# A gated delta-rule layer with a mixture of experts: decay differences in 512 columns, TensorE products from the start, the matrix N negated, and a new order of steps

## The chip, the cores and the metric

One Trainium2 chip, 8 cores. Four sequences of 256 tokens are cut into 8 blocks of 128 tokens, one per core; nothing is exchanged between cores. A core has five engines that run at once, each through its own instructions in order: TensorE (PE in the tables; PEld is its weight loading), VectorE (DVE), ScalarE (ACT), GpSimd (POOL) and SyncE (SP), which issues the DMAs. They wait for one another on semaphores. The metric is the device time of the slowest core, in microseconds.

## The reference, cut to what matters

```python
x = x + layernorm(attention(layernorm(x)))
x = x + layernorm(mixture(layernorm(x)))        # 2 shared and 32 routed experts, 6 chosen

# attention: 16 key heads, 32 value heads, chunks of the sequence
qkvz, ba = x @ W_qkvz.T, x @ W_ba.T
q, k, v  = silu(causal_conv4(q, k, v));  q, k = rmsnorm(q), rmsnorm(k)
beta = sigmoid(b);  g = cumsum(-exp(A_log) * softplus(a + dt_bias))
decay = where(tril, exp(g[:, None] - g[None, :]), 0)
M = where(stril, (k * beta) @ k.T * decay, 0)
T = inverse(I + M)                              # unit lower triangular
v_new = T @ (v * beta) - T @ (k * beta * exp(g)) @ state
out = (q * exp(g)) @ state + (q @ k.T * decay) @ v_new
state = state * exp(g_last) + (k * exp(g_last - g)).T @ v_new
h = norm_w * rmsnorm(out) * silu(z);  attention = h @ W_out.T
```

## The kernel before, in words

**Tiling.** A core works on up to 256 tokens in two chunks of 128 (the second is its own). The 16 key heads are taken as 8 pairs; a pair has two halves (one key head and two value heads each), so a pair's inverse is 8 matrices of 128x128: 2 halves, 2 value heads, 2 chunks.

**A pair's steps.** `fill` (L568) projects k, q, v0, v1, z in fp32 into one of two PSUM banks; ScalarE copies the last conv tap out (`evict`, L847), VectorE adds the three other taps (L1091), ScalarE applies SiLU. GpSimd squares the keys (`sq`), TensorE sums them (`kn`), ScalarE takes the root, GpSimd scales (`norm`). `kk` makes the key products; VectorE masks them (`mask`, L1113). `cap` on GpSimd (L1346) makes min(g_row - g_col, 0) in the tile `ex`, four instructions per half with a per-partition column each; ScalarE takes the exponential, VectorE multiplies it into `nt` (L1121), ScalarE casts this to the fp16 matrix `n16`, GpSimd keeps the rest in `nl16`. For pair 0, `cap` runs on VectorE from rows that TensorE makes.

**The inverse** is built up by doubling, seven levels: TensorE products `x_` and `w_`, VectorE predicated copies into `t16` and `u16` (`t_` L1127, `u_` L1137), ScalarE copies into `x16` with a factor of -1 (`xe`). At level 0, `w_` (L624) takes -I times N for both: eight products of 64 columns, and one of 512 columns that puts the odd columns of -N into WT_BANK, from where `u_` copies them. Then come the guess and correction steps (`y0` to `vn`), the outputs (`o`), and the gated norm and output projection (`sqr`, `hsum`, `hz`, `ss`, `ln`, `rex`, `ht`, `proj`).

**What sets the order.** The table PLACES gives each step of each pair a place from 1 to 1054. Every engine runs its own part of each step in that order, and so do SP's loads. Nothing is rearranged at run time: a waiting instruction holds all that is behind it on its engine. Places named `warmh` and `warm` are products on TensorE that compute nothing used.

**The start.** SP issues the loads in a row: x, the identity, the weights of k, the gate weights `wba`, the row `dta` (dt_bias and A_log, sent to all partitions), the taps `cw`, the weights of q, the masks and triangles `cst`, the weights of v, and so on. VectorE and ScalarE normalise x, TensorE transposes it (L529), ScalarE copies it out as `xT` (L817). The gate products (L539) wait for xT and for both gate loads together (`s_gatew` at 32).

**The end.** After the last pair come two layer norms, the router, the experts' first products (L780) and second products (L796).

Of the kernel before, what the change touches and what calls it, by code (L numbers as in the profile page):

```python
# [59 lines left out]
WARM_NORMS = 32  # L60
# [26 lines left out]
    ("evict", "kn"): (34, 133, 278, 356, 497, 628, 761, 887), ("qsq", 0): (35, 153, 342, 475, 736, 768, 889, 991),  # L87
    ("warmh", 9): (36,), ("tap2", "v0"): (37, 100, 220, 296, 454, 597, 714, 852),
    ("tap3", "v0"): (39, 102, 224, 300, 459, 600, 718, 859), ("nexp", 0): (40, 139, 282, 364, 510, 642, 772, 898),
    ("cap", 1): (41, 77, 119, 305, 379, 496, 627, 780), ("fill", "v1"): (42, 95, 214, 292, 446, 592, 723, 851),  # L90
# [1391 lines left out]
```

## Time and profile before

| | us |
|---|---|
| Median of 3 runs (311.18 to 312.21) | 311.23 |
| The profiled execution | 312.3 |
| Its span, slowest core (core 6) | 310.5 |
| Spans of the eight cores | 307.0 to 310.5 |
| PE busy, of the span of core 6 | 277.2 (89%) |
| DVE, ACT, POOL busy | 207.6, 192.2, 149.7 |

The profile is one execution; the pages and views are of core 6 where nothing else is said. A busy share is an average over stages: what ends the waits in one stage says what that stage is bound by. The granted clock is TensorE's: 1.00 is 2.4 GHz and 0.50 is 1.2 GHz.

### The profile page before, as it was taken

What the parts mean: (1) busy time and instruction counts of PE and PEld (TensorE: products, weight loads), DVE (VectorE), ACT (ScalarE), POOL (GpSimd) and SP (SyncE); (2) the same over time, 40 slices, a digit from 0 to 9 for tenths busy, and PEclk for the clock granted to TensorE, in tenths of its full rate; (3) what the DMA queues carried; (4) which work ended last, traced back from release to release, by engine and by line L of the source; (5) the groups of instructions that cost most, each with busy time, mean ns of one, the idle gap of its engine ahead of it and who ended that gap; (6) DMA issues with size and microseconds to landing.
All of it is one profiled execution on the core that took longest, in us unless ns stands there. A gap on an engine that the chain in (4) does not pass through costs nothing. (4 is left out here: it accounts for less than half of the span.)

```text
span 310.5 us, 7234 instructions; the slowest of 8 cores (307.0 to 310.5 us)
## 1 busy us (share of the span) xinstructions
PE 277.2 (89%) x2709; PEld 232.4 (75%) x2709; DVE 207.6 (67%) x460; ACT 192.2 (62%) x350; POOL 149.7 (48%) x172
## 2 busy tenths in 40 slices
PE   1798769889999999999999989999898789999994
PEld 0677557767887887878878778797686467999882
DVE  2277971599987799789878787897754223434702
ACT  2268787764887887969986996788543461322000
POOL 1235983267079927986864785556390410000000
PEclk9999987999999999999999999999999999999999
DMA  4957011675104661527192090703007980061000
GB/s 120 316 173 211 4 69 50 256 227 184 34 13 150 250 170 36 204 103 184 41 341 83 17 348 13 253 2 99 7 2 223 332 310 2 2 263 43 2 0 17
DMA packets 12298, 40.01 MB, mean 129 GB/s; under 512 B 2404, under 2 KB 7016, under 8 KB 10728
## 3 DMA queue, kind: packets, MB, share of 16 engines
q1 hardware_dynamic: 12264, 39.55, 38.7%
q8 instruction: 22, 0.36, 0.4%
q14 instruction: 12, 0.10, 0.1%
HBM read 39.36 MB, written 0.18 MB: 127 GB/s over the span
## 5 line engine op out<-in xcount | busy, mean ns | idle before, releaser
L568 PE MATMUL fill<-xT,wt 128*128 128x256 f32 (+2 forms) x384 | 78.4, 348 | 2.0 <-DVE sil L1091 1.4
L568 PEld LDWEIGHTS fill<-xT,wt 128*128 128x128 f32 x384 | 60.9, 200 | 9.1 <-DVE sil L1091 2.4
L1091 DVE SCALAR_TENSOR_TENSOR sil<-fill,cw,sil 128x255 f32<-128x255 f32 (+1 forms) x144 | 58.7, 472 | 5.1 <-ACT sil L847 5.1
L1135 DVE CAST_PREDICATED t<-levm,x_bank 128x512 f16<-128x512 uint8 x48 | 34.0, 708 | 23.4 <-PE x_bank L644 22.0
L1359 POOL TENSOR_SCALAR ex<-grow,za 128x128 f32<-128x128 f32 x56 | 39.5, 720 | 0.7 <-DVE nt L1121 0.7
L1146 DVE CAST_PREDICATED u<-levm,wt_bank 128x512 f16<-128x512 uint8 x48 | 33.7, 703 | 2.1 <-PE wt_bank L651 1.3
L954 ACT ACTIVATE x<-x_bank 128x512 f16<-128x512 f32 x40 | 23.8, 594 | 17.2 <-PE x_bank L621 16.8
L847 ACT ACTIVATE sil<-fill,cw 128x256 f32<-128x256 f32 x48 | 20.4, 472 | 9.8 <-PE fill L568 9.7
L1402 POOL TENSOR_TENSOR hsq<-hsq,qsq 128x512 f32<-128x512 f32 x8 | 10.2, 1274 | 31.2 <-ACT hsq L976 31.2
L621 PEld LDWEIGHTS x_bank<-t,n 128*128 128x128 f16 x384 | 16.8, 98 | 10.1 <-DVE t L1135 6.8
L621 PE MATMUL x_bank<-t,n 128*128 128x64 f16 x384 | 19.5, 194 | 3.1 <-DVE t L1135 2.8
L1395 POOL TENSOR_TENSOR qx<-cross,exb 128x512 f32<-128x512 f32 x16 | 20.3, 1280 | 2.7 <-ACT cross L937 2.3
L644 PEld LDWEIGHTS x_bank<-x,u 128*128 128x128 f16 x320 | 13.7, 97 | 10.3 <-ACT x L954 6.7
L1343 POOL TENSOR_TENSOR nl<-nt,n 128x512 f16<-128x512 f32 x16 | 18.5, 1158 | 4.7 <-ACT n L942 4.7
L651 PE MATMUL wt_bank<-u,x 128*128 128x64 f16 (+1 forms) x384 | 19.5, 194 | 0.7 <-ACT x L956 0.7
L806 ACT ACT_TABLE_LOAD x14 | 18.0, 1283 | 1.0 <-PEq L1474 0.7
L644 PE MATMUL x_bank<-x,u 128*128 128x64 f16 x320 | 16.0, 193 | 2.4 <-ACT x L954 2.2
L994 ACT ACTIVATE lnv<-mv,bias 128x1 f32<-128x1 f32 x3 | 0.9, 297 | 28.0 <-DVE mv L1210 28.0
L739 PE MATMUL products<-wo,hz 128*128 128x256 f32 x64 | 16.7, 391 | 1.4 <-DVE hz L1184 1.4
L651 PEld LDWEIGHTS wt_bank<-u,x 128*128 128x128 f16 (+1 forms) x384 | 14.8, 100 | 2.4 <-ACT x L956 1.4
L1388 POOL TENSOR_TENSOR at<-kqm,ex 128x512 f32<-128x512 f32 x8 | 11.2, 1394 | 11.1 <-DVE kqm L1113 6.7
L1157 DVE TENSOR_TENSOR rr<-vtok,r_bank 128x512 f16<-128x512 f32 x16 | 10.9, 682 | 7.5 <-PE r_bank L680 7.5
(199 smaller groups left out, 635.0 us busy)
## 6 DMA issues: line engine op xcount, KB each, us to landing
wt<-wqkvz SPq DMA_DIRECT2D x7, 1536.0 KB, 9.0
w1s<-w SPq DMA_DIRECT2D x7, 768.0 KB, 10.4
wo<-wout SPq DMA_DIRECT2D x8, 512.0 KB, 6.7
grow<-rowsc SPq DMA_DIRECT2D x7, 512.0 KB, 5.0
wt<-w SPq DMA_DIRECT2D x1, 3072.0 KB, 14.8
t<-eye SPq DMA_DIRECT2D x12, 128.0 KB, 2.5
u<-eye SPq DMA_DIRECT2D x12, 128.0 KB, 2.7
sil<-w SPq DMA_DIRECT2D x1, 1536.0 KB, 19.3
```

The costliest lines, as they stand in the source:

```text
L568: mm = nc.tensor.matmul(dst[:, at_col:at_col + TOK - first], w[:, c, s, kt], xT[:, kt, first:TOK], start=(kt == 0), stop=(kt == KT - 1))
L621: mm = nc.tensor.matmul(X_BANK[:, m * 64:(m + 1) * 64], N[:, m], r, start=True, stop=True)
L644: mm = nc.tensor.matmul(X_BANK[:, m * 64:(m + 1) * 64], Ut[:, m], halves(X, n)[:, m, :, 0], start=True, stop=True)
L651: mm = nc.tensor.matmul(o, l, r, start=True, stop=True)
L847: ins = nc.scalar.activation(sil[:, p % 2, s, SIL[k]], src, ACT.Copy, scale=c)
L954: ins = nc.scalar.mul(halves(x16[:], n)[:, :, :, 0], packed(X_BANK, n), -1.0)
L1091: nc.vector.scalar_tensor_tensor(out=dst, in0=src, scalar=c, in1=dst, op0=ALU.mult, op1=ALU.add).then_inc(s_tap, 1)
L1135: nc.vector.copy_predicated(halves(t16[:, p % 2], n)[:, :, :, 0], by4(2 * n, n), packed(X_BANK, n)).then_inc(s_tup, 1)
L1146: nc.vector.copy_predicated(halves(Ut, n)[:, :, :, 1], by4(2 * n + 1, n), packed(WT_BANK, n)).then_inc(s_uup, 1)
L1343: nc.gpsimd.tensor_tensor(nl16[:, p % 2, these], nt[:, s].rearrange("p v c i -> p (v c) i"), n16[:, p % 2, these], ALU.subtract).then_inc( ...
L1359: ins = nc.gpsimd.tensor_scalar(ex[:, p % 2, s, v, c], grow[:, p % 2, s, v, c], za[:, c, h:h + 1], 0.0, ALU.subtract, ALU.min)
L1395: nc.gpsimd.tensor_tensor(qx[:, p % RING, s], cross[:, p % 2, s].unsqueeze(1).to_broadcast([P, 2, 2, P]), exb[:, p % 2, s].unsqueeze(2).to ...
```

## The change

Seven edits, and a new table of places:

1. `cap` on GpSimd: per half pair one subtraction of 512 columns (row minus a column that is broadcast) and, behind a semaphore of its own, one minimum with 0 of 512 columns, instead of four instructions of 128 columns.
2. TensorE runs 13 products of 512 columns on the zeroed tile `x16` ahead of the transposes. VectorE zeroes `x16` as its first instruction; GpSimd did before.
3. The loads `wba` and `dta` go ahead of the weights of k. The gate products wait for `wba` alone; ScalarE waits for `dta`.
4. The constants load in two parts: the triangles early, the three masks later.
5. The masks are negative, so N and `n16` hold -N. The factor -1 falls away in `xe`, comes in at `cross`, turns subtractions into additions in `rr` and `r1h`, and the norm weight is negated once by GpSimd.
6. At level 0, `w_` has no 512-column product; `u_` copies the odd columns straight from `n16`.
7. `WARM_NORMS` 36 instead of 32, and four more such products ahead of the router's.

```diff
-    ("gate", 0): (1,), ("fill", "k"): (2, 53, 169, 237, 393, 529, 667, 786), ("gate", 1): (3,),
+    ("gate", 0): (1,), ("fill", "k"): (2, 53, 169, 237, 395, 530, 667, 787),
...
-WARM_NORMS = 32
+WARM_NORMS = 36
+WARM_FIRST = 13
+WARM_GAP = 4
...
-    c32[:, 1] = t < j
+    c32[:, 1] = -1.0 * (t < j)
...
             sp.dma_start(cst[:, 0], c32[:, 0]).then_inc(s_ident, 16)
+            sp.dma_start(wba_sb[:], wba.rearrange("(k p) n -> p k n", p=P)).then_inc(s_gatew, 16)
+            sp.dma_start(dta_sb[:], dta.partition_broadcast(P)).then_inc(s_dta, 16)
             first_weights(COL["k"], COL["k"] + 1).then_inc(s_wt_k, 16)
-            sp.dma_start(wba_sb[:], wba.rearrange("(k p) n -> p k n", p=P)).then_inc(s_gatew, 16)
-            sp.dma_start(dta_sb[:], dta.partition_broadcast(P)).then_inc(s_gatew, 16)
...
-            sp.dma_start(cst[:, 1:5], c32[:, 1:5]).then_inc(s_cst, 16)
+            sp.dma_start(cst[:, 4:6], c32[:, 4:6]).then_inc(s_cst, 16)
...
+            sp.dma_start(cst[:, 1:4], c32[:, 1:4]).then_inc(s_masks, 16)
...
+            pe.wait_ge(s_x16, 1)
+            for _ in range(WARM_FIRST):
+                nc.tensor.matmul(Y_BANK[:, :], x16[:, 0], x16[:, 0:4].rearrange("p m i -> p (m i)"), start=True, stop=True)
+
             pe.wait_ge(s_ident, 16)
             pe.wait_ge(s_gd, GD_LN)
...
-                    pe.wait_ge(s_gatew, 32)
+                    pe.wait_ge(s_gatew, 16)
...
-                        nc.tensor.matmul(X_BANK[:, m * 64:(m + 1) * 64], N[:, m], halves(eye[:], 0)[:, 0, :, 0], start=True, stop=True)
-                    nc.tensor.matmul(packed(WT_BANK, 0), eye[:, 0], halves(N, 0)[:, :, :, 1], start=True, stop=True).then_inc(s_wlm, 1)
+                        mm = nc.tensor.matmul(X_BANK[:, m * 64:(m + 1) * 64], N[:, m], halves(eye[:], 0)[:, 1, :, 0], start=True, stop=True)
+                    mm.then_inc(s_wlm, 1)
...
+            idle_products(WT_BANK, WARM_GAP)
             pe.wait_ge(s_ea, EA_XT)
...
-                nc.scalar.copy(cross[:, p % 2, s].rearrange("p a i -> p (a i)"), KQ_BANK[:, P:3 * P]).then_inc(s_cross, 1)
+                nc.scalar.mul(cross[:, p % 2, s].rearrange("p a i -> p (a i)"), KQ_BANK[:, P:3 * P], -1.0).then_inc(s_cross, 1)
...
-                    ins = nc.scalar.mul(halves(x16[:], n)[:, :, :, 0], packed(X_BANK, n), -1.0)
+                    ins = nc.scalar.copy(halves(x16[:], n)[:, :, :, 0], packed(X_BANK, n))
...
+            nc.vector.memset(x16[:], 0.0).then_inc(s_x16, 1)
             dve.wait_ge(s_x, 16)
...
                 if n == 0:
-                    need(dve, s_wlm, p, 6, 1)
+                    need(dve, s_n16, p, 2, 2)
...
+                    nc.vector.copy_predicated(halves(Ut, 0)[:, :, :, 1], by4(1, 0), halves(n16[:, p % 2], 0)[:, :, :, 1]).then_inc(s_uup, 1)
+                    return
...
-                                        R_BANK[:, :], ALU.subtract).then_inc(s_r, 1)
+                                        R_BANK[:, :], ALU.add).then_inc(s_r, 1)
...
+                    nc.gpsimd.tensor_scalar(nw_sb[:], nw_sb[:], -1.0, None, ALU.mult).then_inc(s_nwn, 1)
...
-                for n in range(4):
-                    v, c = n // 2, n % 2
-                    h = 4 * p + 2 * s + v
-                    ins = nc.gpsimd.tensor_scalar(ex[:, p % 2, s, v, c], grow[:, p % 2, s, v, c], za[:, c, h:h + 1], 0.0,
-                                                  ALU.subtract, ALU.min)
-                ins.then_inc(s_cap, 1)
+                h = 4 * p + 2 * s
+                row = grow[:, p % 2, s]
+                col = za[:, :, h:h + 2].rearrange("p c v -> p v c").unsqueeze(3).to_broadcast([P, 2, 2, P])
+                nc.gpsimd.tensor_tensor(ex[:, p % 2, s], row, col, ALU.subtract).then_inc(s_rc, 1)
+                pool.wait_ge(s_rc, 2 * p + s - 1)
+                part = ex[:, p % 2, s].rearrange("p v c i -> p (v c i)")
+                nc.gpsimd.tensor_scalar(part, part, 0.0, None, ALU.min).then_inc(s_cap, 1)
```

The order on **TensorE at the start**, before (`fill0` holds k, `fill1` q, the rows of 128x64 are the gate products, L547 to L554 make the sums of g):

```order
L529 MATMUL x_bank<-cst,xn 128x128 x4
L539 MATMUL products<-wba_sb,xT 128x64 x4
L568 MATMUL fill0<-xT,wt 128x256 x4
L568 MATMUL fill1<-xT,wt 128x132 x2
L547 MATMUL wt_bank<-cst,scal 64x128
L548 MATMUL products<-scal,cst 128x64
L549 MATMUL y_bank<-scal,cst 128x64
L554 MATMUL x_bank<-cst,scal 128x128 x4
```

and of the change:

```order
L531 MATMUL y_bank<-x16 128x512 x13
L537 MATMUL x_bank<-cst,xn 128x128 x4
L547 MATMUL products<-wba_sb,xT 128x64 x4
L576 MATMUL fill0<-xT,wt 128x256 x4
L555 MATMUL wt_bank<-cst,scal 64x128
L556 MATMUL products<-scal,cst 128x64
L557 MATMUL y_bank<-scal,cst 128x64
L562 MATMUL x_bank<-cst,scal 128x128 x4
```

Thirteen products stand ahead of the transposes, and the first half of q has left its place ahead of the sums of g.

**VectorE where pair 1 begins its inverse**, before (`qraw` is a tap of q of the next pair, `u` and `t` are level 0):

```order
L1148 CAST u<-wt_bank 64x8x64
L1091 SCALAR_TENSOR_TENSOR sil<-fill,cw,sil 128x253 x2
L1091 SCALAR_TENSOR_TENSOR qraw<-fill,cw,qraw 128x128 x4
L1146 COPY_PREDICATED u<-levm,wt_bank 128x512
L1135 COPY_PREDICATED t<-levm,x_bank 128x512
L1091 SCALAR_TENSOR_TENSOR qraw<-fill,cw,qraw 128x128 x2
```

and of the change:

```order
L1162 CAST u<-wt_bank 64x8x64
L1101 SCALAR_TENSOR_TENSOR sil<-fill,cw,sil 128x253 x2
L1154 COPY_PREDICATED u<-levm,n 128x512
L1101 SCALAR_TENSOR_TENSOR qraw<-fill,cw,qraw 128x128 x2
L1145 COPY_PREDICATED t<-levm,x_bank 128x512
L1101 SCALAR_TENSOR_TENSOR qraw<-fill,cw,qraw 128x128 x4
```

Level 0 of u reads `n` in SBUF instead of a PSUM bank, and it and t stand ahead of more of the taps.

**TensorE at the end of the last pair**, before (L725 is the square sum of pair 6, L667 the second guess of pair 7, L698 what its first chunk hands on):

```order
L718 MATMUL products<-qx,v0s 128x128
L745 MATMUL wt_bank<-eye 128x256 x4
L698 MATMUL r_bank<-v0s,qx 128x128 x4
L725 MATMUL products<-hsq,ones 128x512
L667 MATMUL y_bank<-r1h,u16 128x128 x4
L677 MATMUL r_bank<-y0,eye 128x512
```

and of the change:

```order
L726 MATMUL products<-qx,v0s 128x128
L753 MATMUL wt_bank<-eye 128x256 x4
L706 MATMUL r_bank<-v0s,qx 128x128 x4
L675 MATMUL y_bank<-r1h,u16 128x128 x4
L733 MATMUL products<-hsq,ones 128x512
L685 MATMUL r_bank<-y0,eye 128x512
```

The guess now stands ahead of the square sum.

## Rows read from the trace of the kernel before

**Rows 1.** Spans and mean granted TensorE clock of three cores

```profile
core 3: 307.0 us, clock 0.997
...
core 5: 308.5 us, clock 0.997
core 6: 310.5 us, clock 0.988
```

**Rows 2.** Windows, core 6: stretch, length, busy time (instructions) per engine, clock, DMA

```profile
6.00:16.00 10.00, 7.38 (x25) 6.08 (x25) 2.16 (x9) 2.29 (x7) 2.02 (x2) 1.00 0.89 278
...
42.00:54.00 12.00, 9.63 (x85) 8.06 (x82) 4.88 (x10) 9.30 (x15) 6.29 (x9) 0.72 0.17 62
60.00:234.00 174.00, 166.96 (x1923) 139.33 (x1921) 146.82 (x294) 134.27 (x237) 115.31 (x125) 1.00 0.38 123
```

**Rows 3.** Timeline of PE, core 6: start, duration, instruction, [idle before <- releaser]

```profile
9.71 1.94 PE L539 MATMUL products<-wba_sb,xT 128*128 128x64 f32 x8 [2.07 <-DMA dta_sb<-dta]
11.44 4.61 PE L568 MATMUL fill<-xT,wt 128*128 128x256 f32 x12
...
25.04 1.99 PE L568 MATMUL fill<-xT,wt 128*128 128x256 f32 x8 [1.17 <-DVE sil L1091]
```

**Rows 4.** Timeline of PE's weight loading, core 6, one form at three times

```profile
9.68 1.78 PEld L539 LDWEIGHTS products<-wba_sb,xT 128*128 128x128 f32 x8 [2.44 <-issue]
...
16.91 0.97 PEld L554 LDWEIGHTS x_bank<-cst,scal 128*128 128x128 f32 x8
...
47.44 3.27 PEld L568 LDWEIGHTS fill<-xT,wt 128*128 128x128 f32 x16 [0.23 <-ACT vtok L883]
```

**Rows 5.** Timeline of ACT, core 6

```profile
7.67 0.59 ACT L817 COPY xT<-x_bank 128x512 f32<-128x512 f32 x1 [2.12 <-PE x_bank L529]
...
15.27 0.84 ACT L847 ACTIVATE sil<-fill,cw 128x256 f32<-128x256 f32 x2 [2.26 <-PE fill L568]
```

**Rows 6.** Timeline of ACT, the first eviction of keys, cores 3 and 5

```profile
14.35 0.84 ACT L847 ACTIVATE sil<-fill,cw 128x256 f32<-128x256 f32 x2 [2.26 <-PE fill L568]
...
15.55 0.47 ACT L847 ACTIVATE sil<-fill,cw 128x256 f32<-128x256 f32 x1 [2.26 <-PE fill L568]
```

**Rows 7.** Timeline of SP, and DMA issues: count, KB each, median us to landing

```profile
1.75 0.42 SPq L358 DMA_DIRECT2D wt<-wqkvz  x1
...
wt<-wqkvz SPq DMA_DIRECT2D x2, 256.0 KB, 5.8
...
cst<-c SPq DMA_DIRECT2D x1, 256.0 KB, 7.5
```

**Rows 8.** Groups by line: busy us, mean ns | idle before, releasers

```profile
L1359 POOL TENSOR_SCALAR ex<-grow,za 128x128 f32<-128x128 f32 x56 | 39.5, 720 | 0.7 <-DVE nt L1121 0.7
...
L1388 POOL TENSOR_TENSOR at<-kqm,ex 128x512 f32<-128x512 f32 x8 | 11.2, 1394 | 11.1 <-DVE kqm L1113 6.7 <-PE products L718 4.1 <-issue 0.3
...
L1266 DVE TENSOR_SCALAR vn<-vn 128x384 f32<-128x384 f32 x1 | 0.3, 349 | 0.0
```

**Rows 9.** PE: line 637 (ns min/median/max, first and last start), and a 512-column product's timeline

```profile
L637 PE MATMUL x_bank<-eye,n x64: 189/192/203, 34.6 to 220.4; 128*128 128x64 f16 x64
...
234.62 0.39 PE L677 MATMUL r_bank<-y,eye 128*128 128x512 f16 x1
234.85 0.22 PE L680 MATMUL r_bank<-y,n 128*128 128x128 f16 x1
```

**Rows 10.** Line 1121 of VectorE (ns min/median/max), one of its long executions, and GpSimd beside it

```profile
L1121 DVE TENSOR_TENSOR nt<-ex,kqm x16: 682/693/2000, 28.8 to 218.3; 128x512 f32<-128x512 f32 x16
...
63.12 1.27 POOL L1388 TENSOR_TENSOR at<-kqm,ex 128x512 f32<-128x512 f32 x1 [6.68 <-DVE kqm L1113]
...
63.49 1.45 DVE L1121 TENSOR_TENSOR nt<-ex,kqm 128x512 f32<-128x512 f32 x1
```

**Rows 11.** Timelines of DVE and PE at the end of the last pair

```profile
243.59 0.69 DVE L1164 TENSOR_TENSOR r1h<-vtok,r_bank 128x512 f16<-128x512 f32 x1 [0.65 <-PE r_bank L698]
...
244.59 0.39 PE L667 MATMUL y_bank<-r1h,u 128*128 128x128 f16 x4
```

More of the change, by code:

```diff
@@ L80 @@
-    ("cap", 0): (19, 66, 99, 183, 358, 450, 581, 758), ("evict", "q"): (20, 72, 192, 262, 431, 572, 692, 823),
[6 rows of a table removed]
[L87 to L90, printed above, removed]
@@ L106 @@
-    ("warmh", 6): (101,), ("fill", "vt0"): (104, 123, 353, 378, 504, 638, 762, 894),
[34 rows of a table removed]
-    ("owts", 0): (320, 568, 634, 750, 885, 986, 987, 988), ("acc", 0): (324, 492, 635, 774, 886, 1000, 1048, 1053),
-    ("warm", 0): (1011,), ("warm", 1): (1016,), ("warm", 4): (1032,), ("warm", 3): (1037,), ("warm", 2): (1039,),
-    ("warm", 6): (1044,), ("warm", 7): (1052,), ("warm", 5): (1054,),
+    ("gate", 0): (1,), ("fill", "k"): (2, 53, 169, 237, 395, 530, 667, 787),
+    ("fill2", "k"): (3, 56, 174, 244, 410, 543, 673, 792), ("gate", 1): (4,),
@@ new lines @@
+    ("evict", "k"): (5, 62, 180, 248, 416, 551, 681, 795), ("gate", 2): (6,),
[3 rows of a table added]
+    ("gate", 3): (13,), ("fill", "q"): (14, 67, 179, 253, 424, 561, 685, 805), ("warmh", 2): (15,),
+    ("siluk", 0): (16, 82, 200, 305, 473, 584, 716, 858), ("fill", "v0"): (17, 81, 199, 281, 432, 575, 696, 828),
+    ("cap", 0): (18, 71, 99, 185, 358, 447, 580, 758), ("sq", 0): (19, 115, 203, 330, 488, 589, 720, 862), ("warmh", 9): (20,),
[6 rows of a table added]
+    ("siluq", 0): (34, 130, 226, 327, 494, 618, 751, 865), ("evict", "kn"): (35, 133, 278, 356, 496, 628, 761, 888),
@@ new lines @@
+    ("qsq", 0): (36, 151, 341, 472, 734, 765, 883, 982), ("tap2", "v0"): (37, 100, 220, 296, 454, 597, 714, 857),
+    ("tap3", "v0"): (39, 101, 224, 300, 459, 600, 717, 860), ("cap", 1): (40, 79, 105, 304, 375, 500, 626, 783),
+    ("fill", "v1"): (41, 95, 214, 292, 446, 593, 722, 853), ("nexp", 0): (42, 138, 282, 364, 510, 641, 773, 898),
+    ("norm", 0): (43, 142, 285, 371, 514, 645, 777, 901), ("fill2", "v1"): (44, 98, 221, 303, 451, 596, 729, 856),
+    ("exb", 0): (45, 106, 152, 391, 406, 566, 815, 935), ("norm", 1): (46, 148, 287, 385, 517, 648, 780, 905),
@@ new lines @@
+    ("exp", 0): (47, 96, 266, 383, 420, 513, 644, 902), ("kk", 0): (48, 146, 299, 386, 518, 649, 781, 906),
+    ("evict", "v1"): (49, 102, 228, 310, 456, 603, 733, 867), ("warmh", 3): (50,),
[5 rows of a table added]
+    ("warmh", 5): (64,), ("mask", 1): (69, 175, 333, 411, 544, 668, 809, 927), ("warmh", 0): (70,),
[5 rows of a table added]
+    ("fill", "vt0"): (103, 122, 353, 379, 504, 638, 762, 894), ("warmh", 6): (107,),
[12 rows of a table added]
+    ("evict", "z"): (149, 171, 343, 489, 623, 743, 881, 1035), ("warmh", 8): (150,),
[21 rows of a table added]
+    ("owts", 0): (320, 556, 634, 750, 886, 987, 988, 989), ("acc", 0): (324, 491, 635, 774, 887, 1000, 1048, 1054),
@@ L144 @@
+    ("warm", 0): (1011,), ("warm", 1): (1016,), ("warm", 3): (1036,), ("warm", 2): (1038,), ("warm", 6): (1043,),
+    ("warm", 4): (1046,), ("warm", 5): (1049,), ("warm", 7): (1053,),
 }
@@ L156, in shape_constants @@
     t, j = i[:, None], i[None, :]
-    c32 = np.zeros((P, 5, P), np.float32)
+    c32 = np.zeros((P, 6, P), np.float32)
     c32[:, 0] = t == j
-    c32[:, 1] = t < j
-    c32[:, 2] = t < j
-    c32[:, 3] = t <= j
-    c32[:, 4] = t > j
+    c32[:, 1] = -1.0 * (t < j)
+    c32[:, 2] = -1.0 * (t < j)
+    c32[:, 3] = -1.0 * (t <= j)
+    c32[:, 4] = t <= j
+    c32[:, 5] = t > j
     eye16 = np.broadcast_to(np.eye(P, dtype=np.float16)[:, None], (P, 5, P)).copy()
@@ L188, in build @@
             ctx.enter_context(nc.psum_tensor(n, [P, 512], F32)) for n in ("x_bank", "wt_bank", "y_bank", "r_bank"))
-        cst = sb("cst", [P, 5, P])
+        cst = sb("cst", [P, 6, P])
         ones_sb = sb("ones", [P, P])
         ones = ones_sb[:]
-        ident, upper, below = cst[:, 0], cst[:, 3], cst[:, 4]
+        ident, upper, below = cst[:, 0], cst[:, 4], cst[:, 5]
         mask3 = cst[:, 1:4].rearrange("p a i -> p (a i)")
@@ L676, in product @@
                 guess = y0[:].rearrange("p n d -> p (n d)")
-                nc.tensor.matmul(R_BANK[:, :], eye[:, 1], guess, start=(c == 0), stop=False, skip_group_check=True)
+                nc.tensor.matmul(R_BANK[:, :], eye[:, 0], guess, start=(c == 0), stop=False, skip_group_check=True)
                 for n in range(4):
@@ L820, in gate @@
                 if k == 0:
-                    act.wait_ge(s_gatew, 32)
+                    act.wait_ge(s_dta, 16)
                     nc.scalar.activation(alog_sb, alog_sb, ACT.Exp).then_inc(s_ga, 1)
@@ L949, in xe @@
                     if p == 0:
-                        act.wait_ge(s_bias, 4)
+                        act.wait_ge(s_x16, 1)
                 else:
@@ L953, in xe @@
                 if n < 6:
-                    ins = nc.scalar.mul(halves(x16[:], n)[:, :, :, 0], packed(X_BANK, n), -1.0)
+                    ins = nc.scalar.copy(halves(x16[:], n)[:, :, :, 0], packed(X_BANK, n))
                 else:
-                    ins = nc.scalar.mul(x16[:, :, 0:64], X_BANK[:, :].rearrange("p (m c) -> p m c", c=64), -1.0)
+                    ins = nc.scalar.copy(x16[:, :, 0:64], X_BANK[:, :].rearrange("p (m c) -> p m c", c=64))
                 ins.then_inc(s_xev, 1)
@@ L1109, in mask @@
                 if p == 0:
-                    dve.wait_ge(s_cst, 16)
+                    dve.wait_ge(s_masks, 16)
                 need(dve, s_at, p - 2, 1, 1)
@@ L1170, in gated_outputs @@
                 if p == 0:
-                    dve.wait_ge(s_nw, 16)
+                    dve.wait_ge(s_nwn, 1)
                 need(dve, s_op, p - 2, 1, 1)
@@ L1308, in _ @@
                 nc.gpsimd.memset(bias[:, n:n + 1], value).then_inc(s_bias, 1)
-            nc.gpsimd.memset(x16[:], 0.0).then_inc(s_bias, 1)
             nc.gpsimd.memset(ones, 1.0).then_inc(s_bias, 1)
             def first_identities(p, which):
+                if p == 2 and which == 0:
+                    pool.wait_ge(s_nw, 16)
+                    nc.gpsimd.tensor_scalar(nw_sb[:], nw_sb[:], -1.0, None, ALU.mult).then_inc(s_nwn, 1)
                 if p >= 2:
```

23 lines of the change are left out of this document (8 added, 15 removed), and 105 rows, old and new, of the table PLACES.

## The prediction

> **What bounds the kernel now.** I read the spans and clocks of the cores first, then busy time by stretch, then the timelines of the stretches in which an engine waits. From 60 to 234 us TensorE is busy 166.96 of 174 us, 96%, VectorE 146.82, ScalarE 134.27, GpSimd 115.31 [rows 2]: the long middle is bound by TensorE, and all that reaches it earlier leaves it earlier. Ahead of the middle lies a ramp in which TensorE is slow or waits. At 9.71 the gate products start, 2.07 us idle behind the load of `dta` [rows 3], although xT was there at 7.67 + 0.59 = 8.26 [rows 5]. From there TensorE works at half its speed: eight weight loads of the gate products take 1.78 us where eight of the same form take 0.97 at 16.91 [rows 4]. The granted clock of that stretch reads 1.00 [rows 2], but the spacing of 1.78 / 8 = 0.22 us is that of the stretch from 47.44 (3.27 / 16 = 0.20 us) [rows 4] and lies in 42 to 54 us, whose mean clock is 0.72 [rows 2]. So I read the start as the 1.2 GHz level. The first eviction of keys therefore comes only at 15.27, 3.83 us after the fills began at 11.44 [rows 3, 5]; eight later products of that form took 1.99 [rows 3].
>
> Whether the ramp counts at the end shows between cores. Cores 3 and 5 have the same mean clock, 0.997. Core 5 evicts its keys 15.55 - 14.35 = 1.20 us later [rows 6] and ends 1.5 us later [rows 1]: a shift at the start arrives whole. Core 6 starts 0.28 us ahead of core 5 and ends 2.0 us behind it, with a clock of 0.988 [rows 1, 5, 6]: its fall of the clock is worth about 2.3 us.
>
> **The change part by part.** The sum is made on the profiled execution, 312.3 us with a span of 310.5; the median of the runs is 311.2, so 1.1 below, and the result is carried over by that.
>
> *The start.* Without the wait for `dta` the gate products can begin with xT, 8.28 instead of 9.71: -1.4 us. If the 13 first products have brought the clock up, the gate products save 1.78 - 0.97 = 0.8 us and the key fills 3.83 - 1.99 = 1.8 us. Together -4.1: the first eviction at 11.2 instead of 15.27. The four transposes might gain too, up to 0.5; I take 0, since the first products can just as well hold them up: 13 x 512 columns at 1.2 GHz are 5.5 us, about what lies between VectorE's first instruction and the normalised x. The key weights are now issued two places later than at 1.75, near 2.7, and with the 5.8 us to landing [rows 7] are there near 8.5, before the fills at 9.2. The triangles keep their place five issues behind 1.75, near 4.2, with half the bytes; with 7.5 us to landing [rows 7] they come near 11.7, beside the key taps on VectorE, and cost nothing unless they are over a microsecond late. The masks, one DMA more on SP's queue, are first used far later. Bounds of the start: -1.4 (the wait alone) to -4.6.
>
> *The 512-column product.* Such a product holds TensorE 234.85 - 234.62 = 0.23 us [rows 9]; eight go. Pair 0 lies in the ramp, seven in the dense middle: -1.6, times the 96%: -1.5. Bounds 0 (if VectorE's level 0 comes last there) and -1.8.
>
> *Level 0 of u from SBUF.* Same count of VectorE instructions. It now reads two SBUF tensors, like `nt`. `nt` takes 0.69 us in the middle of its 16 executions but up to 2.00 [rows 10]; at 63.49 it took 1.45 and ended just behind a GpSimd TENSOR_TENSOR that had run from 63.12 to 64.39 [rows 10]. So such an instruction can be held by GpSimd. The Trainium skill, GPSIMD Engine Reference, section 1 (Specifications), says that GpSimd shares its SBUF interfaces with VectorE, which contends when a VectorE instruction has two SBUF inputs; the trace agrees with 1.45 against 0.69, and without this the sum would be 0.6 lower. Bounds: eight copies held for 2.00 - 0.69 = 1.31 us each, +10.5, and a gain if SBUF reads are faster, at best the 0.349 us of a 384-column SBUF operation [rows 8], 8 x 0.35 = -2.8. I take one copy in five held for 1.45 - 0.69 = 0.76 us, near the median of `nt` and not its maximum: 8 x 0.15 = 1.2, half of it on the path as VectorE has 27 of 174 us to spare in the middle: +0.6.
>
> *The decay differences.* Now 4 x 0.72 = 2.9 us per half pair, 14 times [rows 8]. The subtraction costs about the 1.39 us of `at` [rows 8], also 512 columns with a broadcast input. The minimum of 512 columns has no row: between one piece (0.72) and four (2.88). I take 0.9, nearest to the one-piece end since another 512-column operation with two inputs needs 1.39. So 2.3 per half pair, -0.6 x 14 = -8 us of GpSimd. On the path 0: the line's row names nobody who waits for it, only GpSimd's own idle time [rows 8], and GpSimd is busy 115 of 174 us [rows 2]. If four pieces were right, +1.4 x 2 per pair would be laid on a pair period of (220.4 - 34.6) / 7 = 26.5 us [rows 9], of which GpSimd fills 149.7 / 8 = 18.7 (its busy time in the table above): still cover. What is lost if that cover goes is the key scaling behind it, and with it `kk`.
>
> *The end.* The second guess of pair 7 stood behind the square sum: its operand was ready at 243.59 + 0.69 = 244.28, it ran at 244.59 [rows 11]. The new order puts it first: -0.3. Idle products: 40 behind the last projection before and now, 4 more ahead of the router while its input is copied: 0.
>
> *The rest of the order, signs, `cross` with a factor.* Same forms and counts; I take 0 and 1 us either way.
>
> Sum: -4.1 - 1.5 + 0.6 - 0.3 = -5.3, so 307.0 for a profiled run like this one, 305.9 against the median; I say 306.0.
>
> **The rivals.**
>
> *TensorE stays slow at the start.* Between the first products and the gate products it waits for the normalised x and for xT. For it: the stretch from 42 us shows that the clock can fall again in mid-kernel [rows 2]. Then only the 1.4 us of `dta` remain of the start: 311.2 - 1.4 - 1.5 + 0.6 - 0.3 = 308.6. Against it: the waits at the start are now short, since 13 products reach to about the normalised x and the copy of xT takes 0.59 us [rows 5]. The Trainium skill, TensorE: Matmul & The Clock Gate, Part 1, says that the throttled clock is the default, that activity releases it and idling brings it back; by that rule both outcomes can be had here, and the trace shows both directions.
>
> *The gain of the start is lost in the ramp*, to a weight load or to ScalarE, which has its own work there (9.30 of 12 us busy in 42 to 54 [rows 2]). Then 311.2 - 1.2 = 310.0. Against it: the shift between cores 3 and 5 arrived whole.
>
> *Slower: VectorE is held at level 0.* The subtraction makes GpSimd hold the shared side for 1.39 us at a time where it had pieces of 0.72. If all eight copies are held for 1.31 us, each with TensorE waiting for level 0, the +0.6 becomes +10.5: 311.2 - 5.9 + 10.5 = 315.8. It decides against the change once six of the eight are held in full on the path. Against it: most `nt` are not held, the median is 0.69 [rows 10].
>
> *Falls of the clock.* They are worth up to 2.3 us on the slowest core; as the median run lies 1.1 below the profiled one, it holds about 1.2 of that, so none at all would give 304.8, and one more 308.3. These widen the forecast's range.
>
> **How the numbers follow.** Forecast 306.0: 0.70. Slow start 308.6: 0.13. Lost in the ramp 310.0: 0.11. Held VectorE 315.8: 0.06. Low end: 306.0 less 0.5 (transposes), 0.6 (no holding), 1.2 (no fall of the clock) and 0.7 (order) is 303.0. High end: the slow start with 0.8 of order, 309.4; the other two cases, 0.17, are left out. About 0.5% is what a measurement of this kernel can tell from no change, so the bounds are 309.7 and 312.8: faster 0.83, same 0.11, slower 0.06.
>
> **What would show it.** Right: gate products near 8.3 with eight weight loads in about 1 us, first key eviction near 11.2, the middle shorter by 1 to 2 us, the minimum of 512 columns near 0.9 us with nobody waiting for it. Wrong: gate loads still at 0.22 us each (slow start); an eviction at 11.2 but the first pair's outputs no earlier than before (lost in the ramp); the level 0 copy at 1.5 to 2.0 us with TensorE idle behind it (held).

## The result: 0.6% slower, and the profile after

| | before | changed |
|---|---|---|
| Median (6 runs each) | 311.72 us | 313.98 us |
| Ratio, 95% interval | | 1.0063 [1.0037, 1.0088] |
| Profiled execution, its span | 312.3, 310.5 (core 6) | 313.2, 311.4 (core 4) |
| Mean of the eight cores' spans, over the runs | 308.0 us | 308.9 us |
| Mean of the slowest core's span | 309.7 us | 311.9 us |
| Mean granted clock, over runs and cores | 0.994 | 0.988 |

Medians, here and below, are of all runs, while ratios and averages leave out runs in which one die was slower or the time over 1.5% above the fastest, one of six on either side here. The last three rows average over cores and runs (for before over the 31 runs beside experiments 5 to 8, on one chip). The cores lose 0.9 us on average and the slowest about 2: they also spread further apart.

Spans and clocks of the changed kernel, the three cores of [rows 1] and the slowest:

```profile
core 3: 309.2 us, clock 0.991
core 4: 311.4 us, clock 0.984
core 5: 308.2 us, clock 0.989
core 6: 310.1 us, clock 0.986
```

TensorE at the start, core 6 (start, duration, instruction, [idle before <- releaser]), against [rows 3]:

```profile
1.44 4.34 PE L531 MATMUL y_bank<-x 128*128 128x512 f16 x13 [1.44 <-DVE x L1040]
...
7.77 1.10 PE L547 MATMUL products<-wba_sb,xT 128*128 128x64 f32 x8 [0.68 <-ACT xT L826]
9.98 1.99 PE L576 MATMUL fill<-xT,wt 128*128 128x256 f32 x8 [1.10 <-DMA wt<-wqkvz]
...
20.04 1.12 PE L600 MATMUL fill<-sq,ones 128*128 128x512 f32 x2 [1.15 <-DVE qraw L1101]
```

Its weight loads and the first eviction of keys, against [rows 4, 5]:

```profile
7.77 0.97 PEld L547 LDWEIGHTS products<-wba_sb,xT 128*128 128x128 f32 x8 [0.91 <-ACT xT L826]
```

```profile
12.07 0.84 ACT L856 ACTIVATE sil<-fill,cw 128x256 f32<-128x256 f32 x2 [1.34 <-PE fill L576]
```

On core 6 the start came nearly as forecast: gate products at 7.77, their eight loads at 0.97 us instead of 1.78, the fills of the keys at 1.99 instead of 3.83, the eviction at 12.07 instead of 15.27 although the weights of k now arrive 1.10 us late. Core 4, the slowest, waits longer for them and then fills with its clock down:

```profile
10.59 3.27 PE L576 MATMUL fill<-xT,wt 128*128 128x256 f32 x8 [1.77 <-DMA wt<-wqkvz]
```

Its eviction came at 13.95, 0.57 us earlier than before. On core 7 it came at 11.38 instead of 13.70. Yet core 7 began its first inverse at 32.59, before at 32.48: the ramp took it all back. So it did on the mean of the eight cores: the first eviction came 2.7 us earlier (12.03 instead of 14.72), the first inverse at 33.8 instead of 33.9. What the profile then loses lies in the period of the first pair, from its level 0 to that of the next, with 32.06 instead of 31.23 us; the other six periods together differ by 0.1 us, the end by -0.2. Here is why the ramp took it back, on core 7, first TensorE, then ScalarE (before and after), VectorE and GpSimd:

```profile
14.19 0.62 PE L576 MATMUL fill<-xT,wt 128*128 128x132 f32 x4
...
15.08 1.03 PE L576 MATMUL fill<-xT,wt 128*128 128x256 f32 x4
15.94 0.60 PE L753 MATMUL y_bank<-eye 128*128 128x256 f16 x4
16.38 1.48 PE L576 MATMUL fill<-xT,wt 128*128 128x132 f32 x8
...
19.45 1.13 PE L600 MATMUL fill<-sq,ones 128*128 128x512 f32 x2 [1.15 <-DVE qraw L1101]
21.78 1.99 PE L576 MATMUL fill<-xT,wt 128*128 128x256 f32 x8 [1.21 <-DVE sil L1101]
```

```profile
17.83 0.62 ACT L845 ACTIVATE qraw<-fill,cw 128x128 f32<-128x128 f32 x2 [0.16 <-PE fill L568]
```

```profile
17.09 0.63 ACT L854 ACTIVATE qraw<-fill,cw 128x128 f32<-128x128 f32 x2 [1.75 <-PE fill L576]
```

```profile
25.38 0.86 DVE L1101 SCALAR_TENSOR_TENSOR sil<-fill,cw,sil 128x255 f32<-128x255 f32 x2
26.16 1.68 DVE L1131 TENSOR_TENSOR nt<-ex,kqm 128x512 f32<-128x512 f32 x1
...
30.74 1.14 DVE L1131 TENSOR_TENSOR nt<-ex,kqm 128x512 f32<-128x512 f32 x1
```

```profile
26.02 1.27 POOL L1413 TENSOR_TENSOR qx<-cross,exb 128x512 f32<-128x512 f32 x1 [2.02 <-ACT cross L946]
27.24 1.50 POOL L1376 TENSOR_TENSOR ex<-grow,za 128x512 f32<-128x512 f32 x1
```

The sums of the squared keys (L600) wait 1.15 us for the taps of q (0.29 before), and these begin with ScalarE's copy of q, which waits until both halves of q are filled. The first half (14.19) now stands behind the sums of g; the second, the first four products of the row at 16.38, stands behind half a fill of v0 (15.08) and four products that compute nothing (15.94), where the old order has it ahead of v0. So the copy runs 5.71 us behind the first eviction of keys, before 4.13. One tap of v1 stands ahead of `nt`, and `nt` then runs beside GpSimd's `qx` and subtraction and takes 1.68 us, and 1.14 in the second half, instead of 0.69 twice.

And TensorE's clock falls more often. Windows of core 4 (columns as in [rows 2]; the clock is the number before the DMA share):

```profile
12.00:18.00 6.00, 6.00 (x37) 4.77 (x36) 3.07 (x10) 3.27 (x7) 2.02 (x3) 0.79 1.03 313
18.00:24.00 6.00, 4.03 (x22) 2.50 (x20) 4.40 (x15) 3.40 (x7) 3.49 (x4) 1.00 0.38 126
24.00:30.00 6.00, 5.60 (x21) 4.62 (x22) 2.17 (x7) 3.73 (x8) 1.53 (x3) 0.72 0.92 242
30.00:36.00 6.00, 4.46 (x29) 3.48 (x27) 5.90 (x11) 2.16 (x6) 5.51 (x5) 1.00 0.28 93
36.00:42.00 6.00, 4.62 (x26) 3.63 (x27) 4.88 (x13) 4.48 (x7) 5.91 (x5) 0.72 0.00 0
```

Part of 12 to 18, 24 to 30 and 36 to 42 runs at the 1.2 GHz level, the last two behind stretches in which TensorE was busy 4.0 and 4.5 of 6 us. Before, no core of the profile had a window below 1.00 ahead of 42 us and four had one at all up to 60; now seven cores fall ahead of 42. The Trainium skill, TensorE: Matmul & The Clock Gate, Part 1, says that activity releases the throttle and idling brings it back; the trace agrees with these stretches.

GpSimd's decay differences, by line (against [rows 8]: four times 720 ns):

```profile
L1379 POOL TENSOR_SCALAR ex<-ex 128x512 f32<-128x512 f32 x14 | 21.8, 1557 | 1.2
...
L1376 POOL TENSOR_TENSOR ex<-grow,za 128x512 f32<-128x512 f32 x14 | 15.1, 1078 | 0.2 <-POOL at L1406 0.2
```

### The profile page after: what moved, and what is told of

It reads as the page before. It is cut to its first block, busy times and chain, and to the rows that moved or that the text cites. A ratio compares the mean times of both kernels' runs of the same rounds, so it can differ in the third digit from the quotient of the medians.

```text
span 311.4 us, 7234 instructions; the slowest of 8 cores (306.6 to 311.4 us)
## 1 busy us (share of the span) xinstructions
PE 280.3 (90%) x2722; PEld 231.4 (74%) x2722; DVE 211.0 (68%) x461; ACT 192.3 (62%) x350; POOL 147.9 (47%) x144
## 4 chain that ended last, share of the span: by engine, by line
PE 60%; DVE 15%; ACT 8%; issue 7%; POOL 4%; DMA 4%; SPq 1%; DVEq 0%; POOLq 0%; ACTq 0%
PE fill L576 15%; PE y_bank L805 7%; DVE sil L1101 5%; PE products L789 3%; PE products L747 3%; PE x_bank L629 3%; DVE t L1145 3%; PE x_bank L652 3%; DMA wt<-wqkvz 3%; PE products L618 3%; PE wt_bank L659 2%; PE products L733 2%; PE products L724 2%; PE products L621 2%; PE products L726 2%
## 5 line engine op out<-in xcount | busy, mean ns | idle before, releaser
L576 PE MATMUL fill<-xT,wt 128*128 128x256 f32 (+2 forms) x384 | 79.8, 350 | 4.4 <-DVE sil L1101 2.6
L576 PEld LDWEIGHTS fill<-xT,wt 128*128 128x128 f32 x384 | 59.7, 197 | 12.2 <-DVE sil L1101 4.1
L963 ACT CAST x<-x_bank 128x512 f16<-128x512 f32 x40 | 23.3, 582 | 17.0 <-PE x_bank L629 16.7
L1160 DVE CAST_PREDICATED u<-levm,wt_bank 128x512 f16<-128x512 uint8 x40 | 28.0, 700 | 1.3 <-PE wt_bank L659 1.3
L856 ACT ACTIVATE sil<-fill,cw 128x256 f32<-128x256 f32 x48 | 20.4, 471 | 11.5 <-PE fill L576 11.4
L1379 POOL TENSOR_SCALAR ex<-ex 128x512 f32<-128x512 f32 x14 | 21.8, 1557 | 1.2
L1385 POOL TENSOR_TENSOR kq<-sil,sq 128x256 f32<-128x256 f32 x16 | 11.4, 729 | 12.9 <-ACT sq L920 12.9
```

The costliest lines, as they stand in the source:

```text
L576: mm = nc.tensor.matmul(dst[:, at_col:at_col + TOK - first], w[:, c, s, kt], xT[:, kt, first:TOK], start=(kt == 0), stop=(kt == KT - 1))
L856: ins = nc.scalar.activation(sil[:, p % 2, s, SIL[k]], src, ACT.Copy, scale=c)
L963: ins = nc.scalar.copy(halves(x16[:], n)[:, :, :, 0], packed(X_BANK, n))
L1160: nc.vector.copy_predicated(halves(Ut, n)[:, :, :, 1], by4(2 * n + 1, n), packed(WT_BANK, n)).then_inc(s_uup, 1)
L1379: nc.gpsimd.tensor_scalar(part, part, 0.0, None, ALU.min).then_inc(s_cap, 1)
```

## The experiments

Three theories: A, the earlier start leaves TensorE waiting and its clock falls; B, the new order costs; C, GpSimd's longer instructions hold VectorE. All ratios are against the kernel before on the same chip. The last two columns average the listed spans and clocks of all cores over the runs (before: 308.0 to 308.3 us, 0.993 to 0.995). 1 to 8 ran on one chip, 9 to 12 on a second, 13 and 14 on a third.

| | kernel | ratio, 95% interval | span | clock |
|---|---|---|---|---|
| | the change | 1.0063 [1.0037, 1.0088] | 308.9 | 0.988 |
| 1 | change, old table | 1.0008 [0.9987, 1.0029] | 307.5 | 0.987 |
| 2 | change, no first products | 1.0108 [1.0078, 1.0138] | 310.5 | 0.989 |
| 3 | change, four pieces on GpSimd | 1.0094 [1.0070, 1.0117] | 309.7 | 0.991 |
| 4 | change, idle products in the ramp | 1.0006 [0.9978, 1.0034] | 306.8 | 0.997 |
| 5 | before, start edits alone | 0.9936 [0.9913, 0.9959] | 305.5 | 0.992 |
| 6 | change, old ramp | 0.9965 [0.9947, 0.9982] | 305.5 | 0.992 |
| 7 | 6 and idle products | 1.0027 [1.0000, 1.0054] | 306.0 | 0.996 |
| 8 | 4 with the level 0 product | 0.9992 [0.9958, 1.0026] | 306.6 | 0.996 |
| 9 | change, nt ahead of the tap | 1.0038 [1.0017, 1.0059] | 308.4 | 0.987 |
| 10 | change, q's fills early | 0.9967 [0.9945, 0.9989] | 306.2 | 0.993 |
| 11 | 5 with GpSimd's 512 columns | 0.9983 [0.9960, 1.0007] | 307.1 | 0.986 |
| 12 | 6 with the level 0 product | 0.9976 [0.9950, 1.0003] | 306.3 | 0.992 |
| 13 | 5 with q's fills late | 1.0032 [1.0008, 1.0056] | 308.2 | 0.986 |
| 14 | 5 and a few idle products | 0.9905 [0.9875, 0.9934] | 305.0 | 0.995 |

**1. The old table of places in the changed kernel.**

```diff
-    ("gate", 0): (1,), ("fill", "k"): (2, 53, 169, 237, 395, 530, 667, 787),
+    ("gate", 0): (1,), ("fill", "k"): (2, 53, 169, 237, 393, 529, 667, 786), ("gate", 1): (3,),
...
```

> The changed kernel with the old table of places; all other edits stay. Changed kernel: 314.0 us, before: 311.7. On core 7 the changed kernel evicted its first keys 2.3 us earlier than before (11.38 against 13.70) and began its first inverse 0.1 us later (32.59 against 32.48). Theory A (the clock: an earlier start leaves TensorE waiting in the ramp, and its granted clock falls there): the falls between 18 and 42 us stay, 313 to 315. Theory B (the new order: taps of q come late and a tap of v1 stands ahead of nt, 1.2 + 0.5 us): the first inverse begins 1 to 1.7 us earlier than in the changed kernel, 311.5 to 313. Theory C (GpSimd's 512-column instructions hold VectorE's nt of the first pair, 1.68 and 1.14 us against 0.69 each): nt stays long, 313 to 315.

311.8 us. The new table costs 0.55%, so B holds in part; the falls stay, on seven of eight cores. But 0.9936 is what the start is worth by itself (5), so the old table is not all of it.

**2. No first products.**

```diff
-WARM_FIRST = 13
+WARM_FIRST = 0
```

> The changed kernel without the 13 first products. Theory A (the clock): the start is at the lower level again (gate weight loads near 1.8 us for eight), TensorE waits less in the ramp, no falls ahead of 42 us, mean clocks back to 0.987 to 0.997, and 310.5 to 312, so faster than the changed kernel although it starts later. Theories B and C (order, GpSimd): the start loses its 2.7 us and nothing comes back: 315 to 317.

314.5 us, no faster than the changed kernel and just short of the 315 to 317 of B and C, with falls on seven cores ahead of 42 us all the same, although the first eviction comes at 13.9 on the mean of the cores instead of 12.0. This refutes A as it was put: the earlier start is not what makes the clock fall. The first products are worth about 0.45%, if that, as the intervals overlap a little.

**3. Four instructions of 128 columns on GpSimd**, the old lines of `cap`.

```diff
-                nc.gpsimd.tensor_tensor(ex[:, p % 2, s], row, col, ALU.subtract).then_inc(s_rc, 1)
+                for n in range(4):
...
```

> The changed kernel with the decay differences on GpSimd as four instructions of 128 columns again. Theory C (GpSimd holds VectorE): both nt of the first pair back to about 0.69 us, the first inverse 1 to 1.5 us earlier than in the changed kernel, 312.3 to 313. Theories A and B: nt of the first half stays long, as it also lies beside GpSimd's qx, and 313.5 to 314.5.

`nt` of the second half went back to 0.69, the first half stayed at 1.68 beside `qx`, as A and B said. The time is not told apart from the changed kernel's (1.0094 and 1.0063, intervals overlap).

**4. Idle products where TensorE waits.**

```diff
-                idle_products(Y_BANK, WARM)
+                idle_products(Y_BANK, RAMP.get(k, WARM))
+RAMP = {1: 12, 10: 10, 5: 10, 0: 14, 11: 10, 12: 10}
+    ("warmh", 10): (33.5,), ("warmh", 11): (102.5,), ("warmh", 12): (116.5,),
```

> The changed kernel with 58 more idle products of 256 columns (0.11 us each) at the places of the ramp where TensorE waits, 6 to 10 at a place. Theory A (the clock): the falls of the clock between 18 and 48 us go or become few, mean clock of most cores at 0.994 or above, 308 to 310.5, faster than both kernels. Theories B and C: the falls are not what costs, 313 to 315, or up to 1 us more where the products outlast the wait that they fill.

The edit adds 54, not 58. 312.4 us; in the profiled execution no core fell ahead of 300 us:

```profile
core 1: 305.4 us, clock 0.997
core 2: 307.6 us, clock 0.998
...
core 6: 305.2 us, clock 1.000
```

The average core gained 2.1 us, the slowest 2.4 (309.5 instead of 311.9). Three runs at 313.6 to 313.7 us, which these means leave out, had their latest cores at 311.8 to 311.9 with clocks down to 0.982; with them the slowest core gains 1.8. So falls of the clock cost some 0.4 to 0.6% of the changed kernel. The forecast of 308 to 310.5 was still missed: single cores came late in other runs (7 and 8 show two ways).

**5. The start edits alone**, on the kernel before.

```diff
+            nc.vector.memset(x16[:], 0.0).then_inc(s_x16, 1)
+            pe.wait_ge(s_x16, 1)
+            for _ in range(WARM_FIRST):
...
-                    pe.wait_ge(s_gatew, 32)
+                    pe.wait_ge(s_gatew, 16)
```

> The kernel before with the start edits alone: 13 first products, x16 zeroed by VectorE, wba and dta loaded ahead of the weights of k, the gate products waiting for wba alone. Old order, nothing else. First eviction of keys near 11.5 us on most cores (before: 13.7 to 15.6). Theory A (an earlier start is given back to falls of the clock): mean clocks of 0.990 or less on several cores, 310.5 to 312, no faster than before. Theory B (the order lost it): the shift of 2.5 to 3 us arrives at the end on all cores, 308 to 309.5.

309.9 us, just above the range of B, and the average core 2.5 us shorter. Cores 0 and 3 (clock 0.997) ended at 303.8 and 303.6, where core 3 of before with the same clock needed 307.0 [rows 1]: 3.4 us arrived. The start is real, and the 310.5 to 312 of A did not come. But the clocks that A named came on half of the cores (0.983 to 0.988): five of eight wait 0.6 to 1.6 us for the weights of k, then fill with the clock down (3.90 to 4.13 us for twelve products, 2.44 on the other three, which wait 0.3 to 0.8) and evict at 13.4 to 13.9, where 11.5 had been expected on most.

**6. The old order up to the first inverse.** ScalarE and GpSimd have the same rows as in the changed kernel. On TensorE the first half of q goes ahead of the sums of g, the second ahead of the first half of v0, and four idle products behind the sums of the squared keys; on VectorE two rows change places (in the first part of the cut, 128x132 is q, the 128x256 of L576 behind the sums v0, and L753 the idle products):

```diff
 L576 MATMUL fill<-xT,wt 128x256 x4
+L576 MATMUL fill<-xT,wt 128x132 x2
 L555 MATMUL wt_bank<-cst,scal 64x128
...
-L576 MATMUL fill<-xT,wt 128x132 x2
 L753 MATMUL y_bank<-eye 128x256 x4
+L576 MATMUL fill<-xT,wt 128x132 x2
 L576 MATMUL fill<-xT,wt 128x256 x2
-L753 MATMUL y_bank<-eye 128x256 x4
-L576 MATMUL fill<-xT,wt 128x132 x2
 L576 MATMUL fill<-xT,wt 128x256 x2
 L753 MATMUL y_bank<-eye 128x256 x4
 L600 MATMUL fill<-sq,ones 128x512
+L753 MATMUL y_bank<-eye 128x256 x4
...
-L1101 SCALAR_TENSOR_TENSOR sil<-fill,cw,sil 128x255 x2
 L1131 TENSOR_TENSOR nt<-ex,kqm 128x512
+L1101 SCALAR_TENSOR_TENSOR sil<-fill,cw,sil 128x255 x2
```

> The changed kernel with the old order up to the first inverse (places 1 to 84) and the new order behind it. The same steps stand in both prefixes; on VectorE a single tap of v1 changes its place with nt. If the new order costs in the ramp (theory B): from the first key eviction to the first inverse 19.7 us or less instead of 21.0 to 21.5, nt of the first half 0.69 instead of 1.68 us, and 311 to 312.5. If it costs behind the ramp: 313.5 to 314.5 as the changed kernel.

310.3 us. All that the new table costs is in these places, and what stands behind them is better than the old (0.9965 against 1.0008 in 1).

**7. Idle products on top of that.**

```diff
+RAMP = {1: 6, 9: 14, 5: 6, 0: 18, 10: 10, 11: 10}
```

> The kernel of the run beside this one (old order up to the first inverse) with 48 more idle products of 256 columns at the places where TensorE waits. If the two losses of the ramp are the order and the falls of the clock, and add: first inverse near 30.7 us on a core that evicts its keys at 11.2, no falls ahead of 60 us, core spans of 303.5 to 306, 307 to 309. If the falls only move: 310 to 312.

Refuted in the sum: half of the cores ended at 305.1 us or earlier, but 12 of 88 above 310, so 312.1, about what was given for falls that only move. Core 2 of the profile is such a core. It began its first inverse 1.8 us behind the mean of the other seven, as its fills of the keys ran with the clock down (4.13 us for twelve products). And its last pair period took 27.1 us, the others' 23.4 on average. VectorE, then TensorE, then windows:

```profile
195.40 1.40 DVE L1156 COPY_PREDICATED u<-levm,n 128x512 f16<-128x512 uint8 x1 [2.29 <-DMA u<-eye]
```

```profile
198.12 0.61 PE L631 MATMUL x_bank<-t,n 128*128 128x64 f16 x8 [2.90 <-DVE t L1147]
198.54 2.06 PE L735 MATMUL products<-hsq,ones 128*128 128x512 f32 x2
```

```profile
192.00:198.00 6.00, 3.22 (x29) 2.65 (x27) 3.71 (x7) 2.46 (x6) 4.27 (x4) 0.98 0.95 311
198.00:204.00 6.00, 5.88 (x50) 4.22 (x51) 5.40 (x16) 4.19 (x6) 1.74 (x2) 0.73 0.06 19
```

The identity that pair 6 copies into is reloaded while the DMA engines are 95% busy; `u` waits 2.29 us, TensorE 2.90, and then its clock is down. Five other cores wait 0.5 to 1.5 us there, so single cores lose more than the rest. Whether this explains every late core was not seen: only one execution has a trace.

**8. The product of level 0 back into 4.**

```diff
-                    mm.then_inc(s_wlm, 1)
+                    nc.tensor.matmul(packed(WT_BANK, 0), eye[:, 1], halves(N, 0)[:, :, :, 1], start=True, stop=True).then_inc(s_wlm, 1)
...
-by4(1, 0), halves(n16[:, p % 2], 0)[:, :, :, 1])
+by4(1, 0), packed(WT_BANK, 0))
```

> The kernel with 58 more idle products in the ramp (new order; 312.4 us, undisturbed cores 305.2 to 307.8), with the 512-column product of level 0 put back and u of level 0 copied from PSUM again. If the product's 0.23 us per pair are worth their time in the middle: pairs 0.2 us longer, 1.5 us slower than without. If level 0 is not bound by TensorE: pair periods equal within 0.1 us and the time within 0.7. If reading SBUF held VectorE: faster.

No difference that can be told in the time (0.9992 against 1.0006). From the first to the last level 0, on cores with clock 1.00 in between, with the product (core 5 of this run) and without (core 6 of 4):

```profile
L647 PE MATMUL x_bank<-eye,n x64: 189/192/203, 32.9 to 215.8; 128*128 128x64 f16 x64
```

```profile
L647 PE MATMUL x_bank<-eye,n x64: 190/192/203, 32.0 to 215.2; 128*128 128x64 f16 x64
```

182.9 us with it, 183.2 without. From 60 to 210 us TensorE is busy 145.38 us with it and 144.61 without: what it no longer computes, it waits. The balance has parts. From one level 0 to the next the first six periods agree to 0.05 us between the cores of one profile. Without the product the second and the fourth are 0.12 and 0.15 us shorter, the third is 0.45 longer: in it the copy of u, now from SBUF, takes 1.73 us instead of 0.73. The copies, with the product and without:

```profile
L1156 DVE CAST_PREDICATED u<-levm,wt_bank x8: 719/727/741, 34.3 to 216.9; 128x512 f16<-128x512 uint8 x8
```

```profile
L1156 DVE COPY_PREDICATED u<-levm,n x8: 722/834/1726, 33.4 to 216.0; 128x512 f16<-128x512 uint8 x8
```

The last period takes 23.2 to 23.5 us with the product; without it 22.6 to 24.4, and 24.4 on the five cores where the copy of pair 6 waits longest for the reloaded identity or then takes up to 1.85 us. The two edits are undone together, so their prices are not measured apart.

**9, 10. The two parts of that difference apart:** the rows of VectorE alone, and those of TensorE alone. The edit of 9:

```diff
-("tap1", "v1"): (54, 108,
+("tap1", "v1"): (58.5, 108,
```

> The changed kernel with one exchange on VectorE alone: nt of the first half ahead of the first tap of v1. TensorE's fills of q stay as in the changed kernel. If nt's 1.68 us comes from GpSimd's qx beside it, it is 0.69 again, the first inverse comes 1.3 to 1.8 us after... earlier than in the changed kernel (20 us behind the first key eviction instead of 21.0 to 21.5) and 312 to 312.8. If the fills of q decide and nt does not: within 0.5 of the changed kernel's 314.0.

> The changed kernel with TensorE's ramp in the old order (the first half of q ahead of the sums of g, idle products where they were), while VectorE keeps the tap of v1 ahead of nt. If late taps of q cost (they hold the sums of the squared keys): key sums 1.2 us earlier, and 311.5 to 312.5. If the cost is nt beside qx alone: 313.5 to 314.5. Both shares add up to 310.3 against 314.0 if the two parts are independent.

9 gave 312.9 us: `nt` is 0.69 in the first half, but then 1.59 in the second on seven cores; the gain is not told apart from none. 10 gave 310.9, disjoint from the changed kernel: the order of q's fills, with the four idle products that move along, is the cause. On its core 1 the sums of the squared keys wait as little as before the change:

```profile
17.60 1.13 PE L600 MATMUL fill<-sq,ones 128*128 128x512 f32 x2 [0.29 <-DVE qraw L1101]
```

**11. GpSimd's two instructions on top of 5**, the lines of `cap` as in the change. 

> The kernel before with the start edits and GpSimd's decay differences in two instructions of 512 columns; old order, old level 0. Start edits alone gave 309.9 (0.9936). If nobody waits for the decay differences: within 0.5 of that. If the shorter 2.64 us per half pair counts in the middle: 308.5 to 309.3. If the longer instructions hold VectorE: nt of the second half 1.59 instead of 0.69, and 310.5 to 311.5.

311.6 us: they take back 0.47%, just outside the intervals. Core 1, VectorE and GpSimd:

```profile
28.51 1.59 DVE L1127 TENSOR_TENSOR nt<-ex,kqm 128x512 f32<-128x512 f32 x1
```

```profile
28.51 1.04 POOL L1364 TENSOR_TENSOR ex<-grow,za 128x512 f32<-128x512 f32 x1
```

In the old order the subtraction starts with `nt` and both read two SBUF tensors: 1.59 instead of 0.69 us. The Trainium skill, GPSIMD Engine Reference, section 1 (Specifications), names this contention; the trace agrees. That is C, in the old order.

**12. The product of level 0 back into 6**, same edit as in 8. 

> The kernel with the old order up to the first inverse and the new order behind it (310.3, 0.9965), with the 512-column product of level 0 put back and u of level 0 copied from PSUM. If that product cost nothing on the path, as in the other order: 309.8 to 310.8. If the removal had gained 0.23 us a pair: 311.5 to 312.

311.0 against 310.3, intervals overlapping: again no difference.

**13. Start edits and the late fills of q alone:** 5 with TensorE's rows of 6 the other way round. 

> The kernel before with the start edits alone, and TensorE's ramp in the new order (the first half of q behind the sums of g, the idle products where the new table has them); VectorE, ScalarE and GpSimd keep the old order. Start edits alone gave 0.9936 of before. If the late fills of q cost by themselves: first inverse 1.2 us later, falls of the clock more often, 0.9936 plus 0.005 to 0.010, so 311 to 312.5 where before is 311.6. If they cost only beside the new level 0 and the long GpSimd instructions: 309.5 to 310.3.

312.8 us: alone, they turn 0.9936 into 1.0032 and the mean clock from 0.992 to 0.986. So they cost by themselves, 3 us. The four idle products change their place with the fills in 10 and in 13, so the two were not told apart.

**14. Start edits and 22 more idle products at three waits.**

```diff
+RAMP = {9: 10, 0: 12, 10: 8}
```

> The kernel before with the start edits alone and 22 more idle products of 256 columns at three places where TensorE waits in the ramp (ahead of the fills of v1, ahead of the first inverse, ahead of the second product of vt). If the falls between 20 and 45 us are what the slowest core still loses: core spans of 303.5 to 305.5 and 307 to 308.5. If further idle products bring the clock down later on single cores, as on core 2 of the run with 48 of them (a fall at 198 us): 309.5 to 311.5.

308.6 us where before has 312.2, the fastest version of the case (not told apart from 5). Seven of eight cores of the profile do not fall ahead of 300 us; core 4 (306.7, clock 0.990) waited for the weights of k and then filled with its clock down (0.57 from 10 to 14 us), ahead of all these places:

```profile
10.53 3.97 PE L576 MATMUL fill<-xT,wt 128*128 128x256 f32 x12 [1.24 <-DMA wt<-wqkvz]
```

## Why the prediction was wrong

**The step that failed** is "same forms and counts; I take 0 and 1 us either way" for the rest of the order. It measured +3.0 us (1.0063 against 0.9967 in 10, and 1.0032 against 0.9936 in 13). I counted forms, and showed in the order of TensorE's start that the first half of q had left its place, without asking who waits for q's taps. The sums of the squared keys do, because they write the bank that the taps still read, and the keys' chain behind them sets the first inverse. And the half that I showed counts least: of the 1.6 us by which the copy of q came later on core 7, 1.3 stand ahead of its second half (15.08 to 16.38), whose move I did not mention. About 1.2 us is the shift itself: from the first key eviction to the first inverse 21.2 us on core 7, 20.0 on core 1 of 10 (and 20.1 on core 1 of 13, 18.8 on core 0 of 5). The rest goes with more falls of the clock (0.993 down to 0.988): the period of the first pair takes 32.1 us on the mean of the cores and 30.5 in 10, where it is 30.2 on the seven cores without a fall in it. This split is read from single profiles and not measured apart.

**The start, -4.1,** was mis-sized. On core 6 the gate products and both savings of the clock came, but the eviction came at 12.07 instead of 11.2: I had put the weights of k at 8.5, ahead of the fills, and they came at 9.98. Cores with the new order of loads wait up to 2.8 us for them (core 7 of 11), and many then fill with the clock down. 3.4 us of the start arrived on cores that stayed at full clock. On the slowest core it was 2.0 (5), as falls decide which core that is.

**The 512-column product, -1.5,** measured 0 together with the next term (8 and 12). I read 96% busy as bound by TensorE. But a period without the product is 0.15 us shorter at most, the last one aside, and most of the work taken away came back as waits: the inverse is a chain through VectorE and ScalarE.

**Level 0 of u, +0.6,** lies within that zero, with the right mechanism: four of the eight copies took 0.93 to 1.73 us instead of 0.72, 2.1 us more in all where I had taken 1.2, and one of them lengthened its period, by 0.45. The rival of all eight held on the path did not come about.

**The decay differences, 0 on the path,** were mis-sized. The minimum took 1.56 us, not 0.9, so a half pair 2.64 instead of 2.3; and GpSimd's length costs through VectorE, by 0.47% in the old order (11), though no row named anybody who waits. In the new order it could not be told apart from nothing (3).

**The end, -0.3,** came to -0.2: from the last level 0 to the end 90.2 us before (core 3) and 90.0 after (core 7).

**The falls of the clock** should have been a term: I let them only widen the range, by 1.2 us, with the count of before. They measured some 1.8 to 2.4 us on the slowest core (4), in part the same time as the 3.0 above. The nearest rival, "lost in the ramp" at 310.0, had the right place, but named a weight load (core 4 did wait 1.77 us for one) or ScalarE, and left 1.2 us of gain.

Together, with the decay differences as in the old order, -2.0 + 3.0 + 0 + 1.5 - 0.2 = +2.3 us, against +2.0 measured.

## What to carry to other kernels

Where an order is rewritten, follow the chain of the first work through each moved step, PSUM banks included: two half fills moved back, one of them behind 1.3 us of other products (15.08 to 16.38 on core 7), cost about three times what all the rest gained. A busy share of 96% does not say that an engine sets the pace; put a removed piece back and look at the period. With eight cores the slowest counts, so an edit that lets single cores fall or wait costs more than its average.
